# A four-layer graph network: two blocks of layer 2 gathered as edge and sender rows apart, the third sort dealt out over the bodies, long products from PSUM

## The chip, the cores and the metric
The kernel runs on one core of one Trainium2 chip. Time is device microseconds of one launch, the median of three runs; the profile is of one further execution. The engines are named as the profile names them: PE is TensorE (its weight loads are PEld), DVE is VectorE, ACT is ScalarE, POOL is GpSimd, SP is SyncE, which here issues DMAs. A stretch is given in us from the span's first instruction.

## The reference, cut to what matters
There are 3125 nodes with 64 features and 53125 directed edges (25000 random pairs both ways and a loop at each node), sorted by receiver. Each of four layers normalizes x, applies relu and adds its result to x:

```
h = relu(layernorm(x)); x = x + L0(h)   # per SOURCE: sum, max and mean of 32 edge features, then an MLP
h = relu(layernorm(x)); x = x + L1(h)   # attention, 8 heads: softmax over the edges of a receiver,
                                        #   weighted sum of projected sources
h = relu(layernorm(x)); x = x + L2(h)   # msg = silu([edge, sender, receiver] @ W1 + b1) @ W2 + b2,
                                        #   mean over a receiver's edges, then an update MLP
h = relu(layernorm(x)); x = x + L3(h)   # dot products of both ends, signed weighted sums per source
```

What bears on the change is L2's first product. `[edge, sender, receiver] @ W1` is a sum of three 64-wide rows: one for each edge (edge features times a third of W1), one of the sender and one of the receiver.

## The kernel before
Edges lie in lists of 128 partitions x 440 columns, sorted by source (layers 0 and 3) or by receiver (layers 1 and 2). They are worked on in 10 blocks of 44 columns, with rings of two blocks. A row is fetched by index: `gather_blocks` (L688 to L702) issues one indirect DMA per column from POOL, 440 per layer. Engines go through steps; POOL may run ahead of a step's end.

**Layer 0** (L2340 to L2600). POOL gathers edge records by source into a DRAM list. `layer0_sums` then reads it in order: ACT refills masks and features (`fill`), DVE makes two scans per block (L2571, L2576), ACT stores the sums (`pack`, L2543 and L2544). In the same loop `EdgeRows` makes layer 2's edge rows, six units of up to four pairs of columns in each block: ACT packs (L2448), PE transposes, ACT moves (L2457), PE multiplies by W1's edge part (L2437), DVE copies the product out (L2474). When all six are there DVE takes from each row the row ahead of it in the same source's run, in two long passes (L2479, L2485), and SP stores these differences to `tabT` (L2419). Summed along a source's run in source order, differences give rows back, so one scan later adds the source's row to all of its edges.

**Layer 1** (`layer1_stream`, L2821 on). POOL gathers source rows, 44 per block, each block when its half of the ring is free. For each block DVE runs `soften` (L2883: running maxima of logits by scans over 88 partitions x 512), ACT the exponents, PE the supports (`l1s_sup`, L3009). Then come bodies, 54 in all, 3 or 4 in blocks 0 to 8 and 21 in block 9: DVE `weigh` (L2937, twelve weight tiles) and `add` (L2948), PE two by twelve products (L2983). Between them runs the third sort (`OrderSort`), which brings layer 2's list into receiver order: 137 steps of compare and exchange on DVE. In 14 places a step needs partners from other partitions, a turn: PE transposes (L482), ACT copies (L492). After a block's last body DVE makes the steps of that block, 16 at most; PE does its turns after its last body. In block 9 `entries` (L2807) makes the row numbers `ent`.

**Between.** `layer1_tail` (L1263) finishes layer 1 in quads of node tiles, SP stores the tables of sender and receiver rows into `tabT`, and POOL scatters the receivers' rows into the first edge of each run (L1306, 25 indirect DMAs). `source_rows` (the join, L3203) then walks `tabT` in source order, 10 blocks: load, ACT copy, DVE scan (L3279), ACT copy, store. Every other block keeps its `mix` in PSUM, the others in SBUF. Each edge row is now edge plus sender.

**Layer 2** (`layer2_gather`, L1619). POOL first waits for all stores of the join, gathers each run's first row (L1660) and then 440 columns of `tabT` by `ent`. On DVE a block is a product of rows and `begins` (L1750), a scan (L1755), an add (L1759) and, after ACT's silu (L1722), a second scan (L1764); `mix` is in PSUM, `rows` and `begins` in SBUF. The waits are written out by hand in each engine's program:

```
nc.gpsimd.indirect_dma_start(out=first[:, :], ..., in_=K.tabT, ...)      # L1660
gather_blocks(nc, pool, ring, K.tabT, ..., ready, last)                  # 440 columns
v.tensor_tensor(by_entry(mix[:, :, 1:]), ring.rows[:, s, c0:c0 + n, :],  # L1750
                begins[...].unsqueeze(2).to_broadcast([P, n, D]), ALU.mult)
```

## Time and profile before

| | us |
|---|---|
| median of 3 runs (4109.93 to 4115.74) | 4112.88 |
| profiled execution | 4110.97 |
| its span, first to last instruction | 4108.9 |
| POOL busy | 1875.2 (46%) |
| DVE busy | 1703.8 (41%) |
| PE busy | 923.1 (22%) |
| ACT busy | 557.4 (14%) |
| DMA, mean rate | 64 GB/s |

The page cuts the span into 40 slices; the digits are tenths of the slice. POOL works in four stretches, one per layer's gathers, with gaps between them:

```
PE   1200000234325033434334497200000012000001
DVE  8622222444534333443334565553323323443344
POOL 0577666100021744444444000227777753777774
```

By the trace's starts, layer 0's sums run from 837 to 1158, layer 1's blocks from 1320 to 2367, its last 21 bodies to 2503, the borders and the tail to 2617, the join to 2734, layer 2's gathers to 3326 and layer 3's from 3444 to 4034. Shares of the whole span say little here: each stretch has its own limit.

### The profile page before, as it was taken

The numbers are of one execution on the slowest core, as the hardware profiler recorded it, in microseconds if no ns is written. First come the engines' busy times: TensorE is split into PE (matmuls) and PEld (weight loads), VectorE is DVE, ScalarE is ACT, GpSimd is POOL, SyncE is SP. The second block draws the span as 40 slices with busy tenths as digits, with TensorE's granted clock in tenths as the row PEclk, the third lists the DMA queues.
The fourth block names the chain that finished last, engine by engine and source line by source line (L and its number), as shares of the span: only waits on it lengthen the run. The fifth ranks groups of instructions, "written<-read, shape, count | busy, mean of one in ns | idle before, by whom it ended". The sixth has DMA issues, their size and how long they took to land. (4 is left out here: it accounts for less than half of the span.)

```text
span 4108.9 us, 18305 instructions
## 1 busy us (share of the span) xinstructions
PE 923.1 (22%) x4290; PEld 725.5 (18%) x4290; DVE 1703.8 (41%) x3415; ACT 557.4 (14%) x552; POOL 1875.2 (46%) x1883
## 2 busy tenths in 40 slices
PE   1200000234325033434334497200000012000001
PEld 0100000123224023323323385100000001000001
DVE  8622222444534333443334565553323323443344
ACT  0000000044411000000000001451112111211110
POOL 0577666100021744444444000227777753777774
PEclk9855555655655555555555556655555555555555
DMA  2133222033210544252334610451121111322222
GB/s 19 30 92 83 80 58 58 15 158 136 106 65 20 56 46 50 44 52 42 49 42 50 57 56 19 154 163 46 47 53 52 37 45 41 81 66 76 76 63 56
DMA packets 180888, 260.93 MB, mean 64 GB/s; under 512 B 127919, under 2 KB 131625, under 8 KB 171312
## 3 DMA queue, kind: packets, MB, share of 16 engines
q0 software_dynamic: 60800, 106.29, 12.2%
q1 hardware_dynamic: 63504, 138.84, 10.2%
q10 hardware_dynamic: 56480, 14.64, 6.1%
q8 instruction: 37, 0.61, 0.1%
q14 instruction: 67, 0.55, 0.1%
HBM read 147.03 MB, written 112.60 MB: 63 GB/s over the span
## 5 line engine op out<-in xcount | busy, mean ns | idle before, releaser
L699 POOL DMA_INDIRECT l1g_rows<-tab,srct x440 | 432.8, 984 | 497.7 <-PE l1s_sup L3009 366.0
L699 POOL DMA_INDIRECT l2g_rows<-tabT,entd x440 | 454.1, 1032 | 136.2 <-issue 136.2
L699 POOL DMA_INDIRECT l3g_rows<-tab,others x440 | 448.7, 1020 | 141.6 <-issue 141.6
L2363 POOL DMA_INDIRECT l0g_rows<-in_rec_s,ents x440 | 424.3, 964 | 169.5 <-issue 166.7
L2983 PE MATMUL l1s_pa<-l1s_g,l1s_wt 128*128 x1296 | 297.4, 411 | 146.9 <-issue 146.8
L2983 PEld LDWEIGHTS l1s_pa<-l1s_g,l1s_wt 128*128 128x128 f32 x1296 | 287.3, 328 | 189.3 <-issue 189.2
L766 POOL DMA_INDIRECT l0f_res<-sums,ends x25 | 23.7, 947 | 445.0 <-DMA sums<-l0s_sums 437.7
L2937 DVE SCALAR_TENSOR_TENSOR l1s_wt<-iot,l1g_item_rel,l1g_ex 128x128 f32<-128x128 f32 x648 | 175.1, 345 | 59.0 <-issue 58.8
L1306 POOL DMA_INDIRECT tabT<-l1f_tab,begins x25 | 24.7, 990 | 339.4 <-DVE l1f_tab L1449 332.4
L1750 DVE TENSOR_TENSOR l2g_mix<-l2g_rows,l2g_begins 128x2816 f32<-128x2816 f32 (+3 forms) x12 | 31.4, 2616 | 350.0 <-DMA l2g_rows<-tabT,entd 350.0
L2948 DVE TENSOR_TENSOR l1t_acc<-l1t_acc,l1s_pa 128x455 f32 x108 | 55.6, 556 | 249.8 <-remote 153.0
L406 DVE TENSOR_TENSOR sortd_x<-sortd_x 128x256 f32<-128x256 f32 (+1 forms) x128 | 53.2, 415 | 253.7 <-remote 197.2
L2159 DVE COPY l3g_banks<-l3g_q 128x65 f32<-128x65 f32 x12 | 2.7, 229 | 342.9 <-issue 222.8
L2220 PE MATMUL l3t_nmp<-ident,l3t_nmb 128*64 128x128 f32 x2 | 0.7, 448 | 627.7 <-DVEq L2237 627.7
L482 PE MATMUL sortd_turn<-ident,sortd_x 128*128 128x128 f32 x56 | 19.3, 448 | 442.7 <-DVE sortd_x L441 295.5
L2220 PEld LDWEIGHTS l3t_nmp<-ident,l3t_nmb 128*64 128x64 f32 x2 | 0.3, 207 | 627.9 <-DVEq L2237 627.9
L3009 PE MATMUL l1s_sup<-l1g_hw,l1g_rows 128*65 128x16 f32 x880 | 98.6, 269 | 28.4 <-DVEq L2931 28.4
L3009 PEld LDWEIGHTS l1s_sup<-l1g_hw,l1g_rows 128*65 128x65 f32 x880 | 97.5, 231 | 31.1 <-DVEq L2931 31.1
L2474 DVE COPY er_E<-l0s_prod 128x512 f32<-128x512 f32 (+1 forms) x54 | 34.9, 647 | 160.6 <-PE l0s_prod L2437 160.6
L2119 ACT COPY l3g_banks<-l3g_rows 128x2860 f32<-128x2860 f32 (+3 forms) x12 | 55.2, 4598 | 260.6 <-DMA l3g_rows<-tab,others 260.6
L2437 PE MATMUL l0s_prod<-er_W,er_at 128*128 128x128 f32 x396 | 80.8, 364 | 35.7 <-ACT er_at L2457 31.8
L482 PEld LDWEIGHTS sortd_turn<-ident,sortd_x 128*128 128x128 f32 x56 | 8.1, 203 | 453.6 <-DVE sortd_x L441 297.6
(681 smaller groups left out, 2823.6 us busy)
## 6 DMA issues: line engine op xcount, KB each, us to landing
l1s_g<-g SPq DMA_DIRECT2D x54, 390.0 KB
recd<-l0g_rows POOLq DMA_DIRECT2D x8, 2200.0 KB
er_work<-recd SPq DMA_DIRECT2D x8, 2200.0 KB, 7.6
g<-l1g_rows ACTq DMA_DIRECT2D x10, 1430.0 KB
sums<-l0s_sums SPq DMA_DIRECT2D x10, 1408.0 KB, 4.7
tabT<-er_E SPq DMA_DIRECT2D x10, 1408.0 KB, 4.7
t_X<-tabT SPq DMA_DIRECT2D x10, 1408.0 KB, 6.0
tabT<-t_X SPq DMA_DIRECT2D x10, 1408.0 KB, 4.9
```

The costliest lines, as they stand in the source:

```text
L406: v.tensor_tensor(out[0], pair[0], pair[1], ALU.min).then_inc(step, 1)
L482: last = nc.tensor.transpose(banks[h][:, q * P:(q + 1) * P], blocks[:, q], ident)
L699: nc.gpsimd.indirect_dma_start(out=ring.rows[:, s, j, :], out_offset=None, in_=table, in_offset=bass.IndirectOffsetOnAxis(ap=index(b, s, j ...
L1750: v.tensor_tensor(by_entry(mix[:, :, 1:]), ring.rows[:, s, c0:c0 + n, :], begins[:, b * TB + c0:b * TB + c0 + n].unsqueeze(2).to_broadcast ...
L2119: nc.scalar.copy(cut(bank_of(i), C1, n)[:, :, 1:], ring.rows[:, b % RING, c0:c0 + n, C1:].rearrange("p j f -> p f j")).then_inc(spread, 1)
L2363: nc.gpsimd.indirect_dma_start(out=ring[:, s, j, :], out_offset=None, in_=K.a["rec_s"], in_offset=bass.IndirectOffsetOnAxis(ap=K.by_src.en ...
L2437: lt = nc.tensor.matmul(self.prod[:, q * P:(q + 1) * P], self.at[:, 1, q * P:(q + 1) * P], self.W[:, :], start=True, stop=True)
L2474: v.tensor_copy(E[:, 1 + 2 * k:1 + 2 * (k + n), :], self.prod[:, 0:n * P].rearrange("p (j d) -> p j d", d=D)).then_inc(self.placed, 1)
L2937: lt = v.scalar_tensor_tensor(wt[:, n % 2, u], K.iot[:, 0:WIN].unsqueeze(1).to_broadcast([P, H, WIN]), S.item_rel[:, i:i + 1], S.ex[:, bas ...
L2948: lt = v.tensor_tensor(sums, sums, sums_of(pa[n % 2], lo, hi), ALU.add)
L2983: nc.tensor.matmul(pa[b][:, bass.ds(outs[u], D + 1)], wt[:, b, u].rearrange("p h s -> p (h s)"), g[:, b, bass.ds(slots[u], D + 1)], start= ...
L3009: lt = nc.tensor.matmul(sup[0:D + 1, b * 2 * H:(b + 1) * 2 * H], ring.rows[:, s, t, 0:D + 1], S.hw[:, t, :], start=(t == 0), stop=(t == TB ...
```

## The change
Five things are done; the diff, cut to its core, shows in turn `gather_blocks`, POOL in `layer1_tail`, DVE in `layer2_gather`, `EdgeRows.differ`, `entries`, `soften`, the block loops of DVE and PE in `layer1_stream`, and POOL in `source_rows`.

1. **Blocks 0 and 1 of layer 2 are put together from parts.** A new table `tabE` holds the plain edge rows, and `tabS` receivers and senders. POOL gathers the 88 columns of edge rows at the head of `layer1_tail`, into layer 1's ring, after `indexed` and after that half of the ring is free; and 88 columns of sender rows in the join, into `heads`. Layer 2's own gather begins at block 2 with 352 columns. DVE adds the edge rows in one more long add in these two blocks.
2. **Long products read PSUM.** Layer 2 copies each block's `begins` into a spare piece of PSUM first, and `soften` keeps two of its four long operands in PSUM, with one operation more.
3. **The third sort is dealt out.** A block's steps are divided over its bodies; PE makes a share's turns ahead of that body.
4. **Layer 0 makes differences by unit.** Three operations per unit replace the copy and the two passes; unit 0 goes between the two scans, ACT feeds units 0 and 1 ahead of `pack`, and SP stores two tables.
5. **Layer 1's tail** keeps scratch in the ring's spare columns and stores three pieces per quad in place of two.

```diff
-def gather_blocks(nc, pool, ring, table, index, ready, last=None, axis=0):
+def gather_blocks(nc, pool, ring, table, index, ready, last=None, axis=0, ahead=0):
-    for b in range(NBLK):
+    for b in range(ahead, NBLK):
...
+                pool.wait_ge(K.l1.indexed, 1)
+                for b in range(AHEAD):
+                    pool.wait_ge(K.l1.kept[b], NBLK // RING)
+                    pool.wait_ge(K.l1.stored[b], NBLK // RING * 16)
+                    for j in range(TB):
+                        c = b * TB + j
+                        nc.gpsimd.indirect_dma_start(out=edge_rows(K, b)[:, j, :], out_offset=None, in_=K.tabE,
+                                                     in_offset=bass.IndirectOffsetOnAxis(ap=K.head_edge[:, c:c + 1], axis=0)
+                                                     ).then_inc(K.ring1.gathered[b], 16)
...
+                    v.tensor_copy(begin, begins[:, b * TB + c0:b * TB + c0 + n])
+                    v.drain()
+                    if b < AHEAD:
+                        rows = K.heads[:, b]
+                        dve.wait_ge(K.ring1.gathered[b], K.ring1.base[b] + (NBLK // RING + 1) * TB * 16)
+                        dve.wait_ge(K.t2.headed[b], TB * 16)
+                    else:
+                        rows = ring.rows[:, s, c0:c0 + n, :]
+                        dve.wait_ge(landed, count)
+                    v.tensor_tensor(by_entry(mix[:, :, 1:]), rows, begin.unsqueeze(2).to_broadcast([P, n, D]), ALU.mult)
...
+                    if b < AHEAD:
+                        v.drain()
+                        v.tensor_tensor(by_entry(mix[:, :, 1:]), by_entry(mix[:, :, 1:]), edge_rows(K, b), ALU.add)
...
+            v.tensor_tensor(self.back[:, c0 + 1:c0 + 1 + m, :], made[:, 0:m, :], after.unsqueeze(2).to_broadcast([P, m, D]), ALU.mult)
+            v.tensor_copy(self.E[:, c0:c1, :], made)
+            v.drain()
+            v.tensor_tensor(self.back[:, c0:c1, :], made, self.back[:, c0:c1, :], ALU.subtract).then_inc(self.placed, 1)
...
+        v.tensor_copy(K.head_edge[:, :], low[:, head])
...
+        v.drain().then_inc(K.l1.indexed, 1)
...
-                    v.tensor_tensor(A[:, :], bank_s[0:QH, :], A[:, :], ALU.add)
-                    v.drain()
-                    v.scalar_tensor_tensor(A[:, :], A[:, :], 0.2, A[:, :], ALU.mult, ALU.max)
+                    v.tensor_tensor(peak, logit, A[:, :], ALU.add)
+                    v.tensor_tensor(A[:, :], logit, A[:, :], ALU.add)
+                    v.drain()
+                    v.scalar_tensor_tensor(logit, A[:, :], 0.2, peak, ALU.mult, ALU.max)
...
-                    for n in bodies_of(b):
+                    for n, steps in zip(bodies_of(b), steps_of(b)):
                         if n >= 2:
                             add(n - 2)
                         weigh(n)
-                    order.advance(v, steps_of(b))
+                        order.advance(v, steps)
...
                     for n in bodies_of(b):
+                        for turn in order.chunk(n):
+                            turn_blocks(nc, pe, turn, order.banks, ident[:, :], order.step, order.turned)
                         body(n)
-                    for turn in order.chunk(b):
-                        turn_blocks(nc, pe, turn, order.banks, ident[:, :], order.step, order.turned)
...
+                for b in range(AHEAD):
+                    for j in range(TB):
+                        c = b * TB + j
+                        nc.gpsimd.indirect_dma_start(out=K.heads[:, b, j, :], out_offset=None, in_=K.tabS,
+                                                     in_offset=bass.IndirectOffsetOnAxis(ap=K.head_row[:, c:c + 1], axis=0)
+                                                     ).then_inc(S.headed[b], 16)
```

POOL from layer 1's gathers to layer 2's, before. Rows are line, operation, output and inputs, shape and count; `t_first` and `l2g_first` are the single gathers ahead of the join and of layer 2:

```order
L699 DMA l1g_rows<-tab,srct 128x82 x440
L1306 DMA tabT<-l1f_tab,begins 62795x64 x25
L3222 DMA t_first<-tabT,node0ns 128x64
L1660 DMA l2g_first<-tabT,node0nd 128x64
L699 DMA l2g_rows<-tabT,entd 128x64 x440
```

And now, where `cid` holds the two new sets of indices and `l2o_heads` the sender rows:

```order
L706 DMA steps_rows<-tab,srct 128x82 x440
L1314 DMA steps_rows<-tabE,cid 128x64 x88
L1320 DMA tabT<-l1f_tab,begins 59595x64 x25
L3273 DMA t_first<-tabS,node0ns 128x64
L3279 DMA l2o_heads<-tabS,cid 128x64 x88
L1676 DMA l2g_first<-tabS,node0nd 128x64
L706 DMA l2g_rows<-tabT,entd 128x64 x352
```

The 440 columns of layer 2 have become 88 ahead of the scatter, 88 behind `t_first` and 352.

DVE in layer 0's loop, one block, before (`er_` names belong to the edge rows, `l0s_` to the sums):

```order
L2571 SCALAR_TENSOR_TENSOR l0s_totals<-l0s_keeps,l0s_feats 128x1440
L2573 COPY l0s_feats<-st 128x32
L2574 COPY st<-l0s_totals 128x32
L2576 SCALAR_TENSOR_TENSOR l0s_feats<-l0s_bounds,l0s_feats 128x1440
L2578 COPY st<-l0s_feats 128x32
L2470 COPY er_E<-er_last 128x64
L2474 COPY er_E<-l0s_prod 128x512 x5
L2474 COPY er_E<-l0s_prod 128x256
L2481 MEMSET er_back 128x64
L2482 TENSOR_TENSOR er_back<-er_E,afters 128x2752
L2483 COPY er_last<-er_E 128x64
L2485 TENSOR_TENSOR er_E<-er_E,er_back 128x2816
```

And now, up to the second unit behind the scans:

```order
L2602 COPY l0s_feats<-st 128x32
L2604 SCALAR_TENSOR_TENSOR l0s_totals<-l0s_keeps,l0s_feats 128x1440
L2606 COPY l0s_feats<-st 128x32
L2607 COPY st<-l0s_totals 128x32
L2510 TENSOR_TENSOR er_back<-l0s_prod,afters 128x512
L2511 COPY er_E<-l0s_prod 128x512
L2513 TENSOR_TENSOR er_back<-l0s_prod,er_back 128x512
L2611 SCALAR_TENSOR_TENSOR l0s_feats<-l0s_bounds,l0s_feats 128x1440
L2613 COPY st<-l0s_feats 128x32
L2510 TENSOR_TENSOR er_back<-l0s_prod,afters 128x512
L2511 COPY er_E<-l0s_prod 128x512
L2513 TENSOR_TENSOR er_back<-l0s_prod,er_back 128x512
```

The product of the first unit stands between the scans, and each unit does three operations of its own size in place of one and the two passes.

PE at the end of block 3 of layer 1, before (`ISA` is the reading of a register, `hn` the sort's tile):

```order
L2983 MATMUL l1s_pa<-l1s_g,l1s_wt 128x65
L2986 MATMUL l1s_pa<-cid 128x1 x2
L482 MATMUL l1s_bank_s<-ident,hn 128x128 x2
L482 MATMUL l1s_bank_d<-ident,hn 128x128 x2
L482 MATMUL l1s_bank_s<-ident,hn 128x128 x2
L482 MATMUL l1s_bank_d<-ident,hn 128x128 x2
L2996 MATMUL l1s_bank_d<-ident,l1s_terms 88x128 x4
L2996 MATMUL l1s_bank_s<-ident,l1s_terms 88x128 x4
```

And now, in the same block behind its first body:

```order
L3032 MATMUL l1s_pa<-l1s_g,l1s_wt 128x65
L3035 MATMUL l1s_pa<-cid 128x1 x2
L488 MATMUL l1s_bank_s<-ident,hn 128x128 x2
L488 MATMUL l1s_bank_d<-ident,hn 128x128 x2
L488 MATMUL l1s_bank_s<-ident,hn 128x128 x2
L488 MATMUL l1s_bank_d<-ident,hn 128x128 x2
L1256 TENSOR_LOAD item_slot
L1256 TENSOR_LOAD item_out
L3030 MATMUL l1s_pa<-cid 128x512 x2
L3032 ISA
L3032 MATMUL l1s_pa<-l1s_g,l1s_wt 128x65
L3032 ISA
```

The two turns stood behind the block's last body; now they stand behind its first, ahead of the loads and products of the second.

## Rows read from the trace of the kernel before

**Rows 1.** Links of the last chain by line, and three groups, from the page
```profile
POOL l2g_rows L699 10%; POOL l3g_rows L699 8%; DMA t_X<-tabT 1%; POOL l2t_res L1805 1%; ACT t_mix L3250 1%; DMA tabT<-t_X 1%; ACT t_X L3256 1%; POOL l3t_res L2214 0%; DVE l3g_banks L2161 0%; DVE l3g_banks L2185 0%; DVE l2g_mix L1764 0%; DVE t_mix L3279 0%; DVE l2g_mix L1755 0%; DVE l3g_banks L2182 0%; DVE l3g_dot L2168 0%
...
L699 POOL DMA_INDIRECT l1g_rows<-tab,srct x440 | 432.8, 984 | 497.7 <-PE l1s_sup L3009 366.0
L699 POOL DMA_INDIRECT l2g_rows<-tabT,entd x440 | 454.1, 1032 | 136.2 <-issue 136.2
...
L1306 POOL DMA_INDIRECT tabT<-l1f_tab,begins x25 | 24.7, 990 | 339.4 <-DVE l1f_tab L1449 332.4
```

**Rows 2.** Busy time by window (the first line names the columns; x counts)
```profile
core 0: us, PE busy (x) PEld busy (x) DVE busy (x) ACT busy (x) POOL busy (x), PEclk, DMA share, GB/s
836.90:1158.20 321.30, 117.46 (x594) 97.77 (x594) 155.19 (x145) 140.91 (x172) 0.00 (x0) 0.63 0.29 120
1461.10:1516.30 55.20, 16.69 (x67) 13.45 (x67) 9.91 (x30) 0.00 (x0) 42.09 (x44) 0.50 0.39 63
2367.00:2503.00 136.00, 134.47 (x602) 114.29 (x601) 86.02 (x281) 0.00 (x0) 0.00 (x0) 0.50 0.20 57
2734.30:2789.40 55.10, 1.96 (x7) 1.00 (x7) 11.52 (x52) 8.96 (x9) 41.98 (x44) 0.50 0.42 31
2734.30:3326.70 592.40, 19.81 (x46) 10.02 (x46) 203.10 (x142) 107.27 (x73) 454.12 (x440) 0.50 0.22 49
```

**Rows 3.** Timeline of VectorE: first and last operation of soften, block 0
```profile
1416.69 0.42 DVE L2889 TENSOR_SCALAR l1s_bound<-l1s_keep 88x513 f32<-88x513 f32 x1 [2.18 <-issue]
...
1445.31 0.69 DVE L2919 TENSOR_TENSOR l1s_F<-l1s_A,l1s_F 88x512 f32<-88x512 f32 x1 [0.49 <-issue]
```

**Rows 4.** Timeline of VectorE: first and last operation of soften, block 9
```profile
2340.11 0.42 DVE L2889 TENSOR_SCALAR l1s_bound<-l1s_keep 88x513 f32<-88x513 f32 x1
...
2353.58 0.69 DVE L2919 TENSOR_TENSOR l1s_F<-l1s_A,l1s_F 88x512 f32<-88x512 f32 x1
```

**Rows 5.** Timeline of ScalarE: the copy that answers a turn in layer 1
```profile
2146.28 0.27 ACT L492 COPY hn<-l1s_bank_s 128x128 f32<-128x128 f32 x1 [76.71 <-remote]
```

**Rows 6.** Timeline of TensorE: the last transpose of that turn
```profile
2111.14 0.37 PE L482 MATMUL l1s_bank_d<-ident,hn 128*128 128x128 f32 x1 [1.03 <-issue]
```

**Rows 7.** Timeline at the first long product of a block, layer 2
```profile
2790.91 3.10 DVE L1750 TENSOR_TENSOR l2g_mix<-l2g_rows,l2g_begins 128x2816 f32<-128x2816 f32 x1 [35.02 <-DMA l2g_rows<-tabT,entd]
2790.97 3.84 POOL L699 DMA_INDIRECT l2g_rows<-tabT,entd  x1 [0.30 <-issue]
```

**Rows 8.** Groups by line in the join (2617 to 2734)
```profile
L3279 DVE TENSOR_TENSOR_SCAN t_mix<-t_keeps,t_mix 128x2880 f32<-128x2880 f32 x10 | 61.6, 6160 | 0.7
...
L3265 DVE COPY t_keeps<-keeps 128x2816 f32<-128x2816 f32 x10 | 16.2, 1624 | 0.9
...
L1660 POOL DMA_INDIRECT l2g_first<-tabT,node0nd x1 | 1.0, 958 | 113.2 <-DMA tabT<-t_X 113.2
```

**Rows 9.** Timeline of VectorE: soften of block 7 begins
```profile
2162.04 0.42 DVE L2889 TENSOR_SCALAR l1s_bound<-l1s_keep 88x513 f32<-88x513 f32 x1
```

**Rows 10.** Timeline of VectorE in a block of layer 0
```profile
1022.60 3.15 DVE L2571 TENSOR_TENSOR_SCAN l0s_totals<-l0s_keeps,l0s_feats 128x1440 f32<-128x1440 f32 x1
...
1038.06 0.69 DVE L2474 COPY er_E<-l0s_prod 128x512 f32<-128x512 f32 x1 [8.14 <-PE l0s_prod L2437]
...
1043.02 0.69 DVE L2474 COPY er_E<-l0s_prod 128x512 f32<-128x512 f32 x1 [1.58 <-PE l0s_prod L2437]
...
1049.63 3.09 DVE L2479 TENSOR_TENSOR er_back<-er_E,afters 128x2816 f32<-128x2816 f32 x1
```

**Rows 11.** Timeline of ScalarE in that block
```profile
1029.67 2.69 ACT L2543 COPY l0s_sums<-l0s_totals 128x1408 f32<-128x1408 f32 x1 [7.45 <-DVEq L2579]
...
1033.49 0.62 ACT L2448 COPY er_at<-er_work 128x512 f32<-128x512 f32 x1
...
1048.05 1.37 ACT L728 COPY l0s_keeps<-afters 128x1408 f32<-128x1408 f32 x1
...
1054.27 2.70 ACT L2534 COPY l0s_feats<-er_work 128x1408 f32<-128x1408 f32 x1 [3.59 <-DMA er_work<-recd]
```

More of the change, by code:

```diff
@@ L144, in build @@
         K.cid = sb("cid", [P, SORT_W], I32)
+        K.head_edge, K.head_row = (K.cid[:, SORT_W // 2 + i * AHEAD * TB:SORT_W // 2 + (i + 1) * AHEAD * TB] for i in range(2))
         K.pcol = sb("pcol", [P, 1], I32)
@@ L702, in gather_blocks, with pieces @@
             ).then_inc(landed, 16)
-def pieces(ring, last):
-    whole = [(b, 0, TB, ring.gathered[b % RING], ring.base[b % RING] + (b // RING + 1) * TB * 16) for b in range(NBLK - 1)]
+def pieces(ring, last, ahead=0):
+    whole = [(b, 0, TB, ring.gathered[b % RING], ring.base[b % RING] + (b // RING + 1 - ahead // RING) * TB * 16) for b in range(NBLK - 1)]
     return whole + [(NBLK - 1, c, n, sem, base + n * 16) for (c, n), (sem, base) in zip(LAST, last)]
@@ L1648, in layer2_gather @@
         out = K.sums2.rearrange("(p j) d -> p j d", p=P)
-        parts = pieces(ring, last)
+        parts = pieces(ring, last, AHEAD)
         def cut(t, n):
@@ L2420, in store @@
         sp.wait_ge(self.edged, b + 1)
-        sp.dma_start(self.K.tabT[0:L].rearrange("(p j) d -> p j d", p=P)[:, b * TB:(b + 1) * TB, :], self.E[:, 1:, :]).then_inc(self.stored, 16)
+        for table, rows in ((self.K.tabE, self.E[:, :, :]), (self.K.tabT[0:L], self.back[:, 0:TB, :])):
+            sp.dma_start(table.rearrange("(p j) d -> p j d", p=P)[:, b * TB:(b + 1) * TB, :], rows).then_inc(self.stored, 16)
     def project(self, pe, b):
@@ L2439, in project, with pack, move @@
             lt.then_inc(self.multiplied, 1)
-    def move(self, act, b):
-        nc, rows = self.K.nc, self.rows(b)
-        def pack(u):
+    def pack(self, act, b, u):
+        k, n = UNIT_PAIRS[u]
+        i = b * NU + u
+        if i:
+            act.wait_ge(self.flipped, i)
+        self.K.nc.scalar.copy(self.at[:, 0, 0:n * P].rearrange("p (j d) -> p j d", d=D),
+                              self.rows(b)[:, 2 * k:2 * (k + n), RR - D:].bitcast(F32)).then_inc(self.packed, 1)
+    def move(self, act, b, units):
+        for u in units:
@@ L2462, in begin, with differ @@
         v.memset(self.W[:, :], 0.0)
-        v.memset(self.last[:, :], 0.0)
+        v.memset(self.back[:, 0, :], 0.0)
         v.drain().then_inc(self.blank, 1)
-    def differ(self, dve, b):
-        v, E = self.K.nc.vector, self.E
-        if b:
-            dve.wait_ge(self.stored, b * 16)
-        v.tensor_copy(E[:, 0, :], self.last[:, :])
-        for u, (k, n) in enumerate(UNIT_PAIRS):
+    def differ(self, dve, b, units):
+        v = self.K.nc.vector
+        for u in units:
+            k, n = UNIT_PAIRS[u]
@@ L2737, in steps_of @@
 def steps_of(b):
[L2739 removed]
+    n = len(bodies_of(b))
+    cut = [min(SORT_STEPS, b * SORT_SHARE + SORT_SHARE * i // n) for i in range(n + 1)]
+    return [hi - lo for lo, hi in zip(cut, cut[1:])]
 class OrderSort:
@@ L2818, in entries @@
         v.tensor_tensor(ent, low, node, ALU.add)
+        head = slice(0, AHEAD * TB)
+        source, loop = (self.side.rearrange("p h c -> p (h c)")[:, i * AHEAD * TB:(i + 1) * AHEAD * TB] for i in range(2))
+        v.tensor_copy(K.head_edge[:, :], low[:, head])
+        v.tensor_copy(source, K.head_row[:, :])
+        v.tensor_scalar(loop, low[:, head], 0.0, -float(NP), ALU.is_equal, ALU.mult)
+        v.drain()
+        v.tensor_scalar(source, source, float(NP), None, ALU.add)
+        v.drain()
+        v.tensor_tensor(K.head_row[:, :], source, loop, ALU.add)
+        v.drain().then_inc(K.l1.indexed, 1)
 def layer1_stream(K, T):
@@ L3200, in __init__ @@
         self.count = [len(range(i, NBLK, 3)) * 16 for i in range(3)]
+        self.headed = [ph.sem(f"headed{b}") for b in range(AHEAD)]
 def source_rows(K):
```

137 lines of the change are left out of this document (72 added, 65 removed).

## The prediction

> **What bounds the kernel now.** I read the chain of waits first. Its largest links are the row gathers of layers 2 and 3, one indirect DMA of POOL per column: 10% and 8% of the span [rows 1]. The groups of lines say why: 440 gathers of layer 2 keep POOL busy for 454.1 us, and all of its idle time in between (136.2) is issue, so it never waits for another engine. Layer 1's gathers have 497.7 us of idle, 366.0 of it behind PE, and ahead of the tabT scatter POOL waits 339.4 us more. POOL thus bounds layer 2 and has nothing to do at the end of layer 1. Then I read the windows by stage [rows 2]: layer 2's 440 gathers fill 592.4 us, 1.346 each, 1.25 in the first block (55.1 / 44).
>
> The reader is to see a second thing in that table. In a 55-us window of layer 1 in which POOL gathers beside PE's bodies, PE gets through 67 matmuls and is busy for 16.7 us; in the 136 us of the last 21 bodies, without gathers, it does 602 and is busy for 134.5. VectorE shows it too: soften takes 29.3 us beside a gather (1416.69 to 1446.00) [rows 3] and 14.2 without (2340.11 to 2354.27) [rows 4]. And ScalarE answers a turn of the sort that PE ended at 2111.51 only at 2146.28, after a wait of 76.71 in all [rows 5, 6]. POOL's gathers are not free for their neighbours here.
>
> The Trainium skill says (Runtime: NRT & Kernel Launch, Instruction fetch mechanics) that a long kernel's instructions are streamed ahead, the cost "mostly hidden". If a fetch is what the neighbours want for, that rule would leave these windows cheap; the count of matmuls speaks against it. By it the first rival would come out, 3973.
>
> **Layer 2's gather.** 88 of 440 gathers go from behind the join to earlier places: 88 x 1.346 = 118.5 us. The bounds are 1.25 (110) and the same 118.5.
>
> The first long product of a block (L1750) has both inputs in SBUF, and one gather beside it takes 3.84 us [rows 7] instead of 0.95 (41.98 / 44) [rows 2]. With begins in PSUM only one is left. That operations with one do not hold POOL is in the group's sum: 440 x 0.95 = 418, and the 36 us left of 454.1 are twelve such holds, one for each first product, with none left for the other long operations. Eight blocks x 2.9 = 23 us less. Bounds 0 and 23; I take 23. The twelve small copies and drains stand ahead of a product that waits 35 us for its rows: nothing.
>
> The Trainium skill (SBUF — State Buffer, Who interferes with whom) lets a VectorE instruction with two SBUF inputs contend with GpSimd's reads, but infers that a tensor_tensor leaves descriptor generation alone. By the first sentence 23 us go, by the second nothing; the row of 3.84 agrees with the first.
>
> The 88 gathers of sender rows now run in the join, where POOL waits 113.2 us [rows 8]. 88 x 1.25 = 110: they would just fit. But the join's VectorE work has two SBUF inputs in every other scan (five of ten, 6.16 us each) and ten mask copies of 1.62 within SBUF. If each holds POOL for its whole length: 31 + 16 = 47 us late. Between 0 and 47 I take 30, as the product's row holds nearly its whole length (2.9 of 3.10). The join itself is bound by ScalarE's copies and loads, and I give it 3 us for the shared DMA.
>
> Blocks 0 and 1 cost VectorE a second long add each (3.1), but their rows are there at once and POOL is gathering block 2 meanwhile: hidden. If that cover went, +6. Together: -118.5 - 23 + 30 = -111, bounds -141 and -63.
>
> **The edge gathers at layer 1's end.** 88 gathers with no slot of their own. They are released when `indexed` comes, ahead of soften of block 9 (2340), and the second 44 when its ring half is free (block 9's supports done); each takes some 55 us. POOL is idle there, so for POOL they are free. The last bodies are not: PE is busy for 134.47 of 136.0 us and is the path. First window: soften 29.3 instead of 14.2, +15; the other 26 us of it pass at 0.30 of PE's pace (16.69 / 55.20), +18. Second window: 55.2 - 16.7, +38.5. Sum +72. Bounds: 0 if the neighbours lose nothing, +95 if the late rows of the second block push it into the borders too. I take +72, since the window of rows 2 is of the very same work.
>
> **The third sort.** Sort steps and turns move from a block's end to behind each body's weigh, and PE's turn ahead of the body. At present a block's late steps run on the path, from the answer at 2146.28 to the next soften at 2162.04 [rows 9], 15.8 us. In the best case half of that vanishes behind the bodies in each of nine blocks, -71. But a turn that falls in a window is not answered until it ends [rows 5, 6], and now bodies stand behind that answer: VectorE can't weigh the next one. Before, only the sort stood there. Block 4 has its second turn ahead of body 2, so bodies of 6.4 us (134.47 / 21) come after the window beside the steps that are left. Six blocks, 2 to 7, have the 14 turns. Bounds -71 and +84 (rival 4); I take -15, near nothing.
>
> Soften reads and writes PSUM instead of SBUF and has one operation more, 0.69 us [rows 3] in each of ten blocks: +7. It could gain something if an SBUF pair held a gather there; its operands are short, so I leave that out.
>
> **Layer 0.** A block has a period of 35.7 us (321.3 / 9). VectorE waits 8.14 us for the first product [rows 10], as ScalarE first empties the sums (1029.67 to 1033.49) and only then packs [rows 11]; and two passes of 3.09 run behind the last unit, from 1049.63. Now ScalarE feeds units 0 and 1 ahead of the sums, VectorE does unit 0 between the scans, and each unit has three operations of 0.69 with drains, about its present pace (0.69 and a wait of 1.58, 2.27). The new period: scans 7.1 (1022.60 to 1029.67) and unit 0 2.3, sums 3.8, four units at 2.3 (9.2), then the refill of the next block to its end (1048.05 to 1056.97 by ScalarE's rows, 8.9): 31.3. Nine blocks x -4.4 = -40, and +12, an estimate of a third of it, because the first block has nothing to overlap with and the edge rows are now stored twice: -28. Bounds: -60 (the passes' 6.2 gone in each block, nothing added) and +5.
>
> **Small things.** Seven operations for the indices at block 9's start, at most 0.69 each: +3. One more store per quad in layer 1's tail: +2. The join: +3. Sum +8.
>
> **Sum.** -111 + 72 - 15 + 7 - 28 + 8 = -67. The profiled execution took 4110.97 (span 4108.9, 2 us around it); the median shown is 4112.88, 2 above. So 4044 to 4046; I say 4045.
>
> **Rivals.**
> 1. The edge gathers cost nothing at layer 1's end: 4045 - 72 = 3973. For it: POOL has 339.4 us of idle time there, and these gathers need no ring slot that the bodies use. Against it: the window of rows 2. Chance 0.22.
> 2. The sort pays in full, -71 in place of -15: 3989. For it: a turn ahead of a block's first body falls before the window bites. Against it: the late answer [rows 5]. Chance 0.08.
> 3. The product still holds a gather, in PSUM or not (the rule's second sentence): +23, 4068. Chance 0.08.
> 4. Slower: each of blocks 2 to 7 stops at a turn within POOL's window. VectorE waits for ScalarE to the window's end, and two to three bodies follow, each serial with its share of steps, as the turn stands ahead of it (6.4 + 15.8 / 4 = 10.4), and the stopped share (4.0): 25 to 35 us where 15.8 were. The middle is +14 a block, +84 in place of -15, and 4144. It decides from +52, 8.7 us a block, where all the gain is gone. For it: block 6 has three turns, one ahead of each body. Against it: the first of them comes early in the window, when PE and VectorE still run at pace. Chance 0.15.
>
> **How the numbers follow.** The forecast has 0.47. Within 0.2% is 8 us, about what a measurement of this kernel can tell from no change. Faster takes 0.44 of the forecast's 0.47, rivals 1 and 2 whole (0.30), 0.07 of rival 3 and 0.01 of rival 4: 0.82. Rival 4 gives 0.11 to slower, the others 0.01: 0.12. The rest, 0.06, is within. The range reaches from rival 1 with a little of the sort's gain, 3960, up to where most of rival 4 lies, 4130. The forecast's own: 4005 to 4085.
>
> **What would show it.** Right: layer 2's gathers of blocks 2 to 9 fill about 450 us in place of 592 (473.9 - 23), no gather of about 3.8 us beside the first product, and the next gather starts some 30 us behind the join's end; the stretch from block 9's soften to the borders grows by about 70, with PE at some 67 matmuls in 55 us; layer 0's blocks come every 32 us. Wrong: bodies at full pace beside the edge gathers (rival 1); layer 1's blocks 2 to 7 longer by over 9 us each, with VectorE waiting for ScalarE ahead of a weigh (rival 4); head gathers that end 100 us behind the join, which would cost layer 2 most of its gain.

## The result: 3971.43 us, and where they came from

The changed kernel takes 3971.43 us (median of 8 runs, 3962.35 to 3982.17) against 4114.33 for the kernel before, a ratio of 0.965 (95% interval 0.963 to 0.9669): 143 us less, where 68 were forecast. The time itself lies inside the range and close to the first rival's 3973, but not for that rival's reason.

The stretches between the starts of POOL's work, in the two profiled executions, add up to the difference of the spans (4108.9 - 3960.7 = 148.2):

| stretch | before | after | difference | forecast |
|---|---|---|---|---|
| layer 0's list and sums, to layer 1's first gather | to 1320.6 | to 1301.6 | -19 | -28 |
| layer 1's 440 gathers, first to last | 930.2 | 818.1 | -112 | -8 (sort -15, soften +7) |
| from there to the scatter: last sort steps, block 9, last bodies, tail | 324.8 | 392.7 | +68 | +77 (edges +72, small +5) |
| scatter and join, to layer 2's gather | 158.7 | 194.4 | +36 | +33 |
| layer 2's gather | 590.0 | 470.3 | -120 | -141.5 |
| the rest | 784.6 | 783.6 | -1 | 0 |

Windows of the changed kernel's trace, with the columns of [rows 2] (each window, its length, busy us and count by engine, the granted clock's share, DMA share, GB/s): layer 0's sums, layer 1, up to the scatter, the two windows of the edge gathers, scatter and join, layer 2.

```profile
835.96:1139.85 303.89, 143.00 (x594) 120.45 (x594) 164.11 (x224) 139.88 (x172) 0.00 (x0) 0.55 0.40 165
1301.60:2119.70 818.10, 331.63 (x1728) 275.90 (x1728) 381.43 (x1100) 25.42 (x51) 440.89 (x440) 0.51 0.46 55
2119.70:2512.40 392.70, 227.62 (x1094) 188.57 (x1094) 186.61 (x558) 21.18 (x38) 84.60 (x89) 0.54 0.27 42
2195.60:2251.30 55.70, 8.71 (x60) 7.81 (x61) 23.71 (x64) 0.63 (x1) 42.59 (x44) 0.50 0.15 28
2261.10:2316.20 55.10, 19.98 (x84) 17.18 (x82) 4.36 (x14) 0.00 (x0) 41.95 (x44) 0.50 0.17 33
...
2512.40:2706.80 194.40, 23.84 (x125) 17.87 (x125) 108.04 (x125) 103.67 (x43) 147.55 (x116) 0.54 0.59 181
2706.80:3177.10 470.30, 18.52 (x41) 9.31 (x41) 199.54 (x103) 96.84 (x61) 355.48 (x352) 0.50 0.21 54
```

The largest part is layer 1's 112 us, the stretch for which the forecast had next to nothing. The windows of the edge gathers show what was feared: 60 and 84 matmuls in 55 us, beside [rows 2]'s 67.

The page's groups that answer to [rows 1], line, engine, operation, tiles and count, then busy us, mean ns, idle time ahead and its main releaser:

```profile
L706 POOL DMA_INDIRECT steps_rows<-tab,srct x440 | 440.9, 1002 | 377.4 <-PE l1s_sup L3058 245.7
...
L706 POOL DMA_INDIRECT l2g_rows<-tabT,entd x352 | 355.5, 1010 | 115.1 <-issue 115.1
...
L3279 POOL DMA_INDIRECT l2o_heads<-tabS,cid x88 | 120.0, 1364 | 26.8 <-issue 26.8
```

POOL waits for TensorE's supports 245.7 us in place of 366.0: layer 1's blocks have become shorter between one window and the next. The 88 head gathers cost 1364 ns each, not some 950; the timeline around the join's first scan in SBUF shows why:

```profile
2566.09 6.16 DVE L3336 TENSOR_TENSOR_SCAN t_mix<-t_keeps,t_mix 128x2880 f32<-128x2880 f32 x1
2566.22 6.79 POOL L3279 DMA_INDIRECT l2o_heads<-tabS,cid  x1 [0.30 <-issue]
```

One gather stands for the whole scan. The Trainium skill (SBUF — State Buffer, Who interferes with whom) says that a VectorE instruction with two SBUF inputs contends with GpSimd's reads; this row agrees, with 6.79 us beside 6.16.

What the dealt-out sort changes is seen in block 5's bodies, beside the gather window of block 7 of the changed kernel (1876.2 to 1934.0); lines of its timeline, start, length, engine and line:

```profile
1876.16 0.95 POOL L706 DMA_INDIRECT steps_rows<-tab,srct  x1 [14.25 <-PE l1s_sup L3058]
...
1894.86 0.64 PE L488 MATMUL l1s_bank_d<-ident,hn 128*128 128x128 f32 x2
1895.10 0.27 ACT L498 COPY hn<-l1s_bank_s 128x128 f32<-128x128 f32 x1 [18.51 <-PE l1s_bank_s L488]
...
1907.16 0.42 DVE L2936 TENSOR_SCALAR l1s_bound<-l1s_keep 88x513 f32<-88x513 f32 x1 [0.38 <-issue]
...
1938.88 0.69 DVE L2943 SCALAR_TENSOR_TENSOR l1s_bank_d<-l1s_keep,l1s_bank_d 88x512 f32<-88x512 f32 x1 [30.91 <-remote]
```

A turn 18 us into the window is answered within 1 us. VectorE's part of the block's bodies and all of their steps are done at 1907, and the next soften has begun with 27 us of the window still to go. Only then does VectorE stop, and it goes on at 1938.9, some 5 us behind the window's end; TensorE meanwhile does one instruction in 1 to 3 us. In [rows 5, 6] the turn fell behind the stop, and all steps were left for after the window.

### The profile page after: what moved, and what is told of

The parts are those of the page before. It is cut to its first block and busy times, and to the rows that moved or that the text cites. A ratio compares the mean times of both kernels' runs of the same rounds, so it can differ in the third digit from the quotient of the medians.

```text
span 3960.7 us, 18646 instructions
## 1 busy us (share of the span) xinstructions
PE 952.4 (24%) x4290; PEld 748.4 (19%) x4290; DVE 1728.6 (44%) x3533; ACT 556.0 (14%) x552; POOL 1989.1 (50%) x1971
## 5 line engine op out<-in xcount | busy, mean ns | idle before, releaser
L706 POOL DMA_INDIRECT steps_rows<-tab,srct x440 | 440.9, 1002 | 377.4 <-PE l1s_sup L3058 245.7
L706 POOL DMA_INDIRECT l2g_rows<-tabT,entd x352 | 355.5, 1010 | 115.1 <-issue 115.1
L1314 POOL DMA_INDIRECT steps_rows<-tabE,cid x88 | 84.6, 961 | 112.0 <-DVEq L2865 75.9
L3279 POOL DMA_INDIRECT l2o_heads<-tabS,cid x88 | 120.0, 1364 | 26.8 <-issue 26.8
L2464 PE MATMUL l0s_prod<-er_W,er_at 128*128 128x128 f32 x396 | 99.7, 428 | 114.2 <-DVE er_back L2513 63.1
L1775 DVE TENSOR_TENSOR l2g_mix<-l2g_rows,l2g_mix 128x2816 f32<-128x2816 f32 (+3 forms) x10 | 25.1, 2509 | 213.4 <-DMA l2g_rows<-tabT,entd 213.3
L3058 PE MATMUL l1s_sup<-l1g_hw,steps_rows 128*65 128x16 f32 x880 | 99.8, 268 | 69.7 <-issue 38.0
L3058 PEld LDWEIGHTS l1s_sup<-l1g_hw,steps_rows 128*65 128x65 f32 x880 | 98.7, 230 | 72.4 <-issue 38.3
L2464 PEld LDWEIGHTS l0s_prod<-er_W,er_at 128*128 128x128 f32 x396 | 85.3, 316 | 134.2 <-ACT er_at L2486 92.0
```

Source lines behind the costliest of these rows:

```text
L706: nc.gpsimd.indirect_dma_start(out=ring.rows[:, s, j, :], out_offset=None, in_=table, in_offset=bass.IndirectOffsetOnAxis(ap=index(b, s, j ...
L1314: nc.gpsimd.indirect_dma_start(out=edge_rows(K, b)[:, j, :], out_offset=None, in_=K.tabE, in_offset=bass.IndirectOffsetOnAxis(ap=K.head_ed ...
L2464: lt = nc.tensor.matmul(self.prod[:, q * P:(q + 1) * P], self.at[:, 1, q * P:(q + 1) * P], self.W[:, :], start=True, stop=True)
L3058: lt = nc.tensor.matmul(sup[0:D + 1, b * 2 * H:(b + 1) * 2 * H], ring.rows[:, s, t, 0:D + 1], S.hw[:, t, :], start=(t == 0), stop=(t == TB ...
L3279: nc.gpsimd.indirect_dma_start(out=K.heads[:, b, j, :], out_offset=None, in_=K.tabS, in_offset=bass.IndirectOffsetOnAxis(ap=K.head_row[:, ...
```

## The experiments

Ratios are against the kernel before in the same series; the changed kernel's own is 0.965. E1 to E4, E5 to E8 and E9 to E12 ran together, and so did E13 and E14.

### E1 and E2: the sort put back, and the sort alone

E1 takes the dealt-out sort back out of the changed kernel:

```diff
                         weigh(n)
-                        order.advance(v, steps)
+                    for steps in steps_of(b):
+                        order.advance(v, steps)
...
-                        for turn in order.chunk(n):
-                            turn_blocks(nc, pe, turn, order.banks, ident[:, :], order.step, order.turned)
                         body(n)
+                    for n in bodies_of(b):
+                        for turn in order.chunk(n):
+                            turn_blocks(nc, pe, turn, order.banks, ident[:, :], order.step, order.turned)
```

> The changed kernel with the sort's steps and turns put back behind a block's last body, all else as changed. Theory A (layer 1's 112 us come from the dealt-out sort: its steps now run in the part of a gather window in which VectorE and TensorE still keep pace): the stretch from the first to the last gather of layer 1 grows from 818 back to about 925 us, the kernel to about 4080. Rival B (they come from soften's operands in PSUM): the stretch stays near 818, the kernel near 3971.

Measured: 4064.46 us, ratio 0.9917 (0.9896 to 0.9938). E2 is the kernel before with the change's own lines for the sort (item 3 of the change) and nothing else.

> The kernel before with the dealt-out sort alone. Theory A: its layer 1 stretch falls from 930 to about 820 us and the kernel to about 4005. Rival B: no change, about 4112. Rival of the prediction (turns not answered until a window ends): slower than 4120.

Measured: 3959.52 us, ratio 0.9659 (0.9636 to 0.9682). The two stretches from layer 1's first gather to the scatter, E1 and then E2, in windows:

```profile
1307.20:2220.90 913.70, 326.71 (x1711) 275.75 (x1711) 378.44 (x1082) 24.91 (x49) 434.75 (x440) 0.51 0.35 49
2220.80:2619.60 398.80, 232.81 (x1111) 192.40 (x1111) 192.62 (x576) 22.02 (x40) 84.75 (x89) 0.54 0.23 42
```

```profile
1315.70:2134.30 818.60, 330.78 (x1721) 274.64 (x1722) 377.11 (x1092) 25.55 (x51) 444.22 (x440) 0.50 0.40 55
2134.30:2438.40 304.10, 226.67 (x1101) 187.67 (x1100) 184.00 (x551) 21.07 (x38) 0.03 (x1) 0.55 0.27 45
```

Theory A holds, though its 4005 understated the gain, and the fourth rival falls. The sort alone gives all of layer 1's gain (818.6 as after, against 930.2) and 21 us more behind the last gather (304.1 against 324.8): 132 us in the traces. Soften's operands do not matter once the sort is dealt out, since E2 has them in SBUF. And the sort alone is as fast as the whole change (0.9659 and 0.965): on top of it all other parts together add nothing that these runs can tell; without it, in E1, they are worth 0.8%.

In E1 the late answer is back, a row of its ScalarE timeline:

```profile
2115.94 0.27 ACT L498 COPY hn<-l1s_bank_s 128x128 f32<-128x128 f32 x1 [76.50 <-remote]
```

### E3 and E4: no edge gathers, and edge gathers with gaps

E3 leaves the 88 edge gathers out, so that layer 2's first two blocks add other rows:

```diff
                     pool.wait_ge(K.l1.stored[b], NBLK // RING * 16)
-                    for j in range(TB):
-                        c = b * TB + j
-                        nc.gpsimd.indirect_dma_start(out=edge_rows(K, b)[:, j, :], out_offset=None, in_=K.tabE,
```

> The changed kernel without the 88 gathers of edge rows ahead of the scatter (layer 2's blocks 0 and 1 add what lies in the ring instead). Theory: these gathers cost the last bodies 68 us (soften of block 9 to the scatter grew by that), so about 3903. Rival: they are hidden and the 68 us come from the tail's third store and the new index operations: about 3965.

Measured: 3870.81 us, ratio 0.9417 (0.9365 to 0.9468). E4 keeps them and has POOL wait for them to land, four at a time:

```diff
                                                      ).then_inc(K.ring1.gathered[b], 16)
+                        if j % 4 == 3:
+                            pool.wait_ge(K.ring1.gathered[b], K.ring1.base[b] + (NBLK // RING * TB + j + 1) * 16)
```

> The changed kernel with POOL waiting after every fourth edge gather until these four have landed. Theory C (the neighbours lose their pace because issued gathers pile up in the DMA queue, which shows only 15 to 38 us into a window): no pile, the bodies keep their pace, 30 to 60 us less, about 3925. Rival D (each gather that is issued costs its neighbours the same, however they are spaced): the same 68 us over a longer window, about 3970, or more if the gathers end after the scatter's time.

Measured: 3871.62 us, ratio 0.9453 (0.942 to 0.9486). Without the edge gathers the stretch to the scatter is 305.1 us (2124.0 to 2429.1) in place of 392.7: they cost 88 us, more than the 68 by which the stretch grew, because the sort had given back 20 there. With gaps they cost nothing; E4's windows of the two blocks, and the whole stretch:

```profile
2185.40:2256.40 71.00, 53.74 (x281) 46.24 (x281) 47.43 (x143) 0.63 (x1) 43.69 (x44) 0.50 0.21 58
2258.00:2332.60 74.60, 74.60 (x332) 63.13 (x332) 49.97 (x164) 0.00 (x0) 45.98 (x44) 0.50 0.31 84
2116.00:2421.00 305.00, 225.82 (x1097) 185.89 (x1096) 186.73 (x559) 21.43 (x38) 89.72 (x88) 0.56 0.30 54
```

Gathering takes 71 to 75 us for 44 columns in place of 55, but TensorE does 332 matmuls in the second window (E4's 74.6 us) where the changed kernel's does 84. It is busy without a gap. POOL's wait is short, as its timeline shows:

```profile
2198.29 0.94 POOL L1315 DMA_INDIRECT steps_rows<-tabE,cid  x1 [1.72 <-DMA steps_rows<-tabE,cid]
```

1.72 us in place of 0.30: the gathers land some 1.4 us after the last one is issued. So theory C is right in what it forecasts, but its reason, a pile in the DMA queue, is not: in the changed kernel's trace the last packet of an edge gather ends 1.1 to 1.3 us after POOL's instruction, for 42 of the 44 gathers of the window 2261 to 2316, the first and the last among them (1.5 and 2.1 for the other two), and in layer 3's ungapped gather (3297 to 3359 and 3701 to 3759) it is mostly 1.2 to 1.4. Nothing piles up there. In layer 1's window above some gathers land up to 14 us late (those of 1896 to 1919), but behind them it is 1.1 to 1.3 us again while VectorE still stands.

### E5 and E6: gaps in layer 1 as well

```diff
             ).then_inc(landed, 16)
+            if pace and j % pace == pace - 1:
+                pool.wait_ge(landed, ring.base[s] + (it * TB + j + 1) * 16)
```

in `gather_blocks`, for layer 1 with pace 4 (E5) or 11 (E6), the edge gathers with the same.

> The changed kernel with POOL waiting for its gathers to land after every fourth, in layer 1's ten blocks and in the edge gathers. Theory C (a pile of issued gathers is what takes the neighbours' pace): a block's gathers take 71 us in place of 57, but VectorE and TensorE keep pace beside them; where the period of 73 to 99 us was set by work held back to a window's end, it falls to 75 to 85: layer 1's stretch from 818 to some 760, the kernel some 50 us under the one with paced edges alone (ratio 0.945 to 0.933). Rival D (POOL's own pace sets layer 1 now): 10 x 14 us more, ratio 0.975.

Measured: 3872.15 us, ratio 0.9445 (0.9429 to 0.9461), no better than E4 and between the two forecasts (0.933 and 0.975). From the second block on, layer 1's gathers take 85 to 88 us each, and 880.5 us in all (1303.0 to 2183.5), though with 1944 matmuls done by then where the changed kernel has done 1728 at the end of its layer 1. That POOL's pace bounds here, as rival D said, fits this; no run tests it alone.

> The same with a wait after every eleventh gather. Theory C with a pile that builds up within 15 us or more (some 12 gathers): eleven is short enough, windows last 61 us, the kernel is as fast as with four or up to 30 us faster. If four are needed (a pile of eleven already stops the neighbours): between the changed kernel (0.965) and the one paced by four.

Measured: 3777.07 us, ratio 0.9203 (0.9176 to 0.923). Layer 1 and the stretch to the scatter in E6:

```profile
1300.60:2011.20 710.60, 362.14 (x1918) 302.65 (x1918) 420.68 (x1213) 28.14 (x56) 451.11 (x440) 0.50 0.49 67
2011.20:2332.60 321.40, 198.48 (x905) 161.93 (x904) 147.31 (x447) 18.83 (x33) 85.27 (x89) 0.55 0.21 42
```

Layer 1 is down from 818 to 711 us by a wait after every eleventh gather, and the expectation of at most 30 us more than pace 4 was far too low. Beside the edge gathers, however, rows of eleven do not keep the pace; their second window in E6:

```profile
2082.68:2143.05 60.37, 14.88 (x54) 12.28 (x54) 8.63 (x28) 0.00 (x0) 43.20 (x44) 0.50 0.15 37
```

These are 54 matmuls, fewer than the changed kernel's 84. What differs is the length of the gaps: in layer 1 the first wait of each block but the first lasts 7 to 14 us, beside the edge gathers all last 1.6 to 3.1. Whether that is the reason is not shown, and eleven in layer 1 with four for the edges was not run.

### E7: begins from SBUF again

```diff
-                    v.tensor_copy(begin, begins[:, b * TB + c0:b * TB + c0 + n])
-                    v.drain()
+                    begin = begins[:, b * TB + c0:b * TB + c0 + n]
```

> The changed kernel with layer 2's first product reading begins from SBUF again, all else as changed. By the prediction (eight holds of 2.9 us): layer 2's 352 gathers take 493 in place of 470 us, ratio 0.9705 in place of 0.965. By the trace of after (the later blocks take 61.3 us with the hold and without): 8 us or less, ratio 0.965 to 0.967.

Measured: 3959.8 us, ratio 0.9655 (0.9631 to 0.9679). The window of layer 2's gather, and two lines of E7's timeline:

```profile
2701.40:3172.00 470.60, 18.51 (x41) 9.31 (x41) 197.48 (x92) 97.58 (x63) 362.45 (x352) 0.50 0.18 54
```

```profile
2703.56 3.10 DVE L1774 TENSOR_TENSOR l2g_mix<-l2o_heads,l2g_begins 128x2816 f32<-128x2816 f32 x1 [0.16 <-issue]
2703.94 3.54 POOL L706 DMA_INDIRECT l2g_rows<-tabT,entd  x1 [0.30 <-issue]
```

The holds are back (3.54 us here, 2.7 to 3.85 in the later blocks), but POOL's busy time is only 7 us up (362.45 against 355.48), not 23, and 470.6 us is what the changed kernel takes without them (470.3). The holds do lengthen the first three blocks, to 56.4 to 59.0 us from 54.7 to 54.8. But then the changed kernel itself slows down, to 61.3 us and more from its fifth block on, and E7 to 60.6 only in its seventh. The fifth block, in the changed kernel and in E7:

```profile
2928.91:2990.21 61.30, 2.58 (x5) 1.17 (x5) 19.43 (x9) 10.44 (x6) 46.36 (x44) 0.50 0.18 47
```

```profile
2932.03:2989.55 57.52, 2.58 (x5) 1.17 (x5) 19.22 (x8) 10.44 (x6) 44.41 (x44) 0.50 0.17 50
```

In the kernel before, three of the late blocks take 61.3 us with a hold of 3.7 in each, so at that pace a hold costs nothing. What sets the pace, and why it comes sooner without the holds, is not shown.

### E8: gaps in layer 0

Paced edges as in E4, and in `layer0_pass`:

```diff
                         ).then_inc(gathered[b], 16)
+                        if j % 11 == 10:
+                            pool.wait_ge(gathered[b], (j + 1) * 16)
```

> The changed kernel with paced edges (four) and, in layer 0, a wait after every eleventh gather. Theory C: the second sort, which runs beside these gathers at some 2.8 us a step where the first sort needs 0.8, ends far ahead of the last gather, and its list (some 100 us between the last gather and the sums) is set up beside the gathers: some 80 us less than with paced edges alone, ratio 0.945 to 0.926. Rival D: the gathers take some 10 to 60 us longer and nothing else changes, ratio 0.95 to 0.96.

Measured: 3596.97 us, ratio 0.8763 (0.8748 to 0.8778), 275 us under E4. The second sort runs beside these gathers. Its last row on VectorE, before and then in E8 (it begins at 266.2 and at 194.9):

```profile
734.48 0.43 DVE L2314 TENSOR_SCALAR sortd_raw<-sortd_x 128x512 int32<-128x512 int32 x1 [2.04 <-issue]
```

```profile
324.78 0.43 DVE L2344 TENSOR_SCALAR sortd_raw<-sortd_x 128x512 int32<-128x512 int32 x1
```

468 us have become 130, and the list behind it and even layer 0's first sums (first scan at 414 in place of 836) now run beside the gathers, which end at 826 in place of 738. The expectation counted only the list.

### E9 to E12: all gaps, the sort back, the kernel before, a pause

E9 has waits after every eleventh gather in layer 0, layer 1 and the edges.

> The changed kernel with a wait for landing after every eleventh gather in layer 0, in layer 1 and in the edge gathers. If the gains of the runs before add up (layer 0: 0.945 to 0.876; layer 1 and edges by eleven: 0.920): ratio 0.850, some 3490 us. If they overlap: 0.86 to 0.875.

Measured: 3547.86 us, ratio 0.8655 (0.8618 to 0.8692); it beats both kernels by more than any other version. The ratio lies where the gains were to overlap (0.86 to 0.875) and not at the 0.850 of gains that add up; its runs scatter more than others (3519.61 to 3575.13). Beside the edge gathers rows of eleven lose the pace here too, with 37 matmuls in the 58.6 us of the second window (1813.9 to 1872.5).

E10 is E6 with E1's edit.

> Layer 1 and the edge gathers paced by eleven, with the sort's steps and turns behind a block's last body again. Theory E (dealing out the sort pays by moving steps out of the slow part of a gather window, 93 to 132 us unpaced): with no slow part it is worth only the steps' own 15 us in blocks that are not hidden, at most 6 x 15 = 90 and more likely 20 to 60: ratio 0.925 to 0.935 against 0.920. Rival F (it pays by filling VectorE's waits for TensorE, whatever POOL does): as much as unpaced, ratio 0.945 to 0.95.

Measured: 3837.49 us, ratio 0.9354 (0.9324 to 0.9384), against E6's 0.9203. The dealt-out sort is worth 0.015, some 62 us, when the windows have gaps (37 us in the traces, where the two stretches from layer 1's first gather to the scatter take 741.1 and 327.6 us against E6's 710.6 and 321.4), and 0.027 (E1 against the change) to 0.034 (E2) without. So a part of its gain stays when there are gaps, and about half of it goes. That the part which stays is steps that fill VectorE's waits for TensorE, as rival F has it, and the part that goes is steps that get out of the slow part of a window, is argued and not shown, as rows of eleven may leave some of the slow part.

E11 is the kernel before with nothing but E6's and E8's waits in layers 1 and 0.

> The kernel before, with nothing but the wait after every eleventh gather in layers 0 and 1. If the pile of gathers is the cost: the second sort and layer 1's blocks gain as in the changed kernel, 270 us and some 110 to 200, ratio 0.89 to 0.91, faster than the changed kernel with all its parts. If layer 0's gain needs the changed layer 0: ratio 0.95 to 0.97.

Measured: 3621.13 us, ratio 0.8819 (0.879 to 0.8848). These waits alone, put into the kernel before, are worth more than three times the whole change, without any of its parts.

E12 replaces E4's wait by work:

```diff
+                        if j % 4 == 3:
+                            for i in range(12):
+                                nc.gpsimd.memset(pad[:, 2 * i:2 * i + 2], 0.0)
+                            nc.gpsimd.drain()
```

> The changed kernel with POOL doing twelve small memsets and a drain (some 1.5 to 2 us) after every fourth edge gather in place of waiting for them to land. Theory C (outstanding gathers): the pause drains the queue just as well, 1.46 us per four gathers were enough with the wait: ratio 0.945 as with the wait. Rival G (the wait itself, as POOL then issues nothing and holds nothing of its queue): the pause helps little, 0.955 to 0.965.

Measured: 3891.44 us, ratio 0.9465 (0.9449 to 0.9482). So POOL need not wait: a gap in its row of gathers in which it does other work serves as well. These gaps are some 2.3 us, longer than the 1.1 to 1.3 that a gather takes to land, so they do not tell whether what counts is the gap or that everything has landed.

### E13 and E14: how long a row, how short a gap

E13 is E4 with a wait after every twenty-second gather; E14 has only a drain of POOL in place of E4's wait, every fourth.

> The changed kernel with POOL waiting for landing after every twenty-second edge gather (27 us of gathers in a row). Theory H (after some 15 us of gathers in a row the neighbours stop until a gap): of each 27 us about 12 are lost, four times, 40 to 50 us lost of the 88: ratio 0.955 to 0.958 (none lost: 0.945; all lost: 0.965). If the loss does not need a long row: as with four, 0.945.

Measured: 3974.63 us, ratio 0.9676 (0.9641 to 0.9712): nothing is gained, where theory H expected about half.

> The changed kernel with a drain of POOL alone after every fourth edge gather, neither a wait for landing nor other work. If a gap in POOL's issue of some 1.5 us is what the neighbours need: the drain is shorter than that, little is gained, 0.958 to 0.965. If any end of the row will do: 0.945 to 0.948.

Measured: 3890.58 us, ratio 0.9465 (0.9446 to 0.9485): as good as work or waiting, the second of the two expectations. The second window of edge gathers in E13 and in E14:

```profile
2276.90:2333.00 56.10, 20.06 (x83) 17.17 (x82) 4.74 (x15) 0.00 (x0) 41.62 (x44) 0.50 0.14 33
```

```profile
2293.50:2376.10 82.60, 75.06 (x342) 64.06 (x342) 54.26 (x195) 0.00 (x0) 47.44 (x44) 0.50 0.25 68
```

83 matmuls with rows of 22, as with 44, and 342 with rows of four. One gap of 1.7 us in the middle of a block does not bring the pace back once it is lost. The drain is not shorter than the wait, though: E14's gathers take 82.6 us, more than E4's 74.6, so it does not tell how short a gap may be.

## Why the prediction was wrong, point by point

**The step that failed is the third sort:** -15 us, with bounds of -71 and +84; the runs show -132 in the traces of E2, beyond the better bound. The prediction read one late answer [rows 5, 6] as a rule, "a turn that falls in a window is not answered until it ends". But windows have two parts. For their first 15 to 38 us, in the windows that were read, the neighbours keep pace (to 1907 in the one shown, 31 us), and only then are they down to an instruction in some 2 us, as TensorE in the second window of the edge gathers:

```profile
2285.07 0.27 PE L3032 MATMUL l1s_pa<-l1s_g,l1s_wt 128*128 x1 [0.93 <-issue]
2287.18 0.27 PE L3032 MATMUL l1s_pa<-l1s_g,l1s_wt 128*128 x1 [1.84 <-issue]
2289.27 0.27 PE L3032 MATMUL l1s_pa<-l1s_g,l1s_wt 128*128 x1 [1.82 <-issue]
```

The prediction's rows [rows 5, 6] show a turn that came late because the sort stood last. Dealt out, the same steps fall in the first part, as block 5's do above; by E10 that is not all of the gain. The best bound was also too small: it took half of one block's 15.8 us for each block, and about the whole went. From the third block on, the blocks' first gathers start 88.6 us apart in the changed kernel (1441.27 to 2061.73, seven steps) where they started 104.5 apart (1461.10 to 2192.81), 15.9 us less. Rival 2, at 0.08, had the right reason, a turn that falls before the window bites, and its 71 us were still too few. Rival 4 stood on the same misreading; E2 refutes it.

**Soften's +7** does not show: layer 1 takes 818.1 us with it and 818.6 in E2 without.

**The edge gathers** cost the last bodies their pace, as forecast, and at +72 for 88 the sum was low; its terms do not all hold. Soften was to take 29.3 us beside them in place of 14.2. It takes 14.9, since it falls in the first part of its window, as its first and last operations in the changed kernel show:

```profile
2195.39 0.42 DVE L2936 TENSOR_SCALAR l1s_bound<-l1s_keep 88x513 f32<-88x513 f32 x1
...
2209.55 0.69 DVE L2968 TENSOR_TENSOR l1s_F<-l1s_bank_s,l1s_F 88x512 f32<-88x512 f32 x1
```

The second window lost about what was worked out (55.1 us less 20.0 of busy time, 35 against 38.5). That leaves some 53 us for the first window and what hangs on it, all of it behind soften, where 33 were forecast. Rival 1, that they cost nothing, is refuted by E3, though its time came out: the sort's 117 us above the forecast outweighed the terms that fell short.

**Layer 2:** the gathers moved are worth what was said: 470.3 us for 352 stands against 473.9. The 23 us for the product's holds were nothing (E7), as the third rival had it, but not for its reason: the hold does go away (no gather of layer 2 takes over 1.94 us now), only the time does not. The prediction also read too much into the group's sum: the trace of before has nine such holds, of 2.7 to 3.84 us and 22 us in all above 0.95, and the rest of the 36 lies in gathers of at most 1.9 us. The late start by the join came out at 36 against 33, with held gathers as argued.

**Layer 0** gave 19 of 28. A unit was costed at 2.3 us; it takes 4.28, as two rows of VectorE of the changed kernel show, with the wait ahead of each:

```profile
958.15 0.69 DVE L2510 TENSOR_TENSOR er_back<-l0s_prod,afters 128x512 f32<-128x512 f32 x1 [4.47 <-PE l0s_prod L2464]
...
962.43 0.69 DVE L2510 TENSOR_TENSOR er_back<-l0s_prod,afters 128x512 f32<-128x512 f32 x1 [2.23 <-PE l0s_prod L2464]
```

All three operations read the product in PSUM, so TensorE may write the next only after the third, and a block comes mostly every 33.9 us, not every 31.3.

**What the parts come to.** The part that gives the change its name nets almost nothing: layer 2's gather and join give -84, the edge gathers take 88. The sort gives -132 and layer 0 -19; the sum is -147.

**Left open:** what the neighbours lack in the slow part. The rows above say only "issue". It is no growing queue of gathers (E4), and not the clock, which is granted at 0.50, the lower of its two levels (1.2 GHz), in the window with 84 matmuls and in the one with 332. Nor does the trace show a wait for instructions to be read from memory: from 2272 to the end of the changed kernel's second window of edge gathers every DMA packet is the gathers' own, and TensorE still issues its instructions, from 2279 on mostly 1.4 to 3 us apart:

```profile
DMA packets 1120, 1.15 MB, mean 26 GB/s; under 512 B 560, under 2 KB 560, under 8 KB 1120
q0 software_dynamic: 1120, 1.15, 14.4%
```

By the Trainium skill (SBUF — State Buffer, Who interferes with whom) it would not be a port of SBUF either, for TensorE at least, as PE and ACT "never wait on anyone". No run here tests the ports; TensorE does lose two thirds of its pace in these windows (84 matmuls in 55.1 us, 332 in 74.6). Nor is it known how short a gap suffices, nor how long a row may be: four beside the edge gathers keep the pace, eleven do not, and in layer 1, with longer gaps, eleven serve better than four.

## What to carry to other kernels

Before moving long rows of indirect gathers beside other engines' work, look at how many instructions those engines get through in such a window against one without, and break the row up with a short wait after every few gathers: here that was worth 12% in the kernel before (E11), three times a whole rearrangement. Count again afterwards, as the length of row that serves one stage (eleven in layer 1) does not serve another (the edge gathers). Work that shares a window should come first in it, in small pieces; what stands last falls behind the window's end as a whole. Read what a hold on an engine costs from the length of its whole stretch, not from its busy time, and ask how long the last reader keeps a buffer before giving a finer pipeline its old pace.

## What the runs showed that was not expected

- POOL's row of indirect gathers slows TensorE and VectorE, not at once but after 15 to 38 us. Rows of 11 shorten layer 1 (711 us against 818), but beside the edge gathers rows of 11 and of 22 both lose the pace (54 matmuls in 60 us and 83 in 56, against 342 in 83 with rows of four).
- Gaps of mostly 1.6 to 2.4 us after every fourth gather, by a wait, small memsets or a drain alike, keep TensorE at 332 to 342 matmuls where it had 84.
- One scan with both inputs in SBUF holds a gather for its whole length (6.79 us beside 6.16), yet holds of 2.7 to 3.85 us in every block of layer 2 (E7) change nothing in the length of its gather as a whole.
